# Extra TensorE products in the last batch of a cross-attention stage

### What is the reference?

```python
# x (16, 224, 512), context (16, 750, 384), 16 heads of 32
q = (x @ Wq).reshape(B, N, HEADS, hd).transpose(0, 2, 1, 3)
k = (context @ Wk).reshape(B, M, HEADS, hd).transpose(0, 2, 1, 3)
v = (context @ Wv).reshape(B, M, HEADS, hd).transpose(0, 2, 1, 3)
scores = jnp.einsum('bhid,bhjd->bhij', q, k) * scale
scores = jnp.where(context_mask[:, None, None, :], scores, max_neg)
attn = jax.nn.softmax(scores, axis=-1)
out = jnp.einsum('bhij,bhjd->bhid', attn, v)
return out.transpose(0, 2, 1, 3).reshape(B, N, DIM) @ Wo
```

### What was edited?

A helper issues products of a 128x128 and a 128x256 part of the query weights into the PSUM bank of a unit that comes next, waiting for that bank as the unit would; nothing reads them, and the unit overwrites them. It is called in the last batch only, in its third and fourth head groups, and once behind them: 3 + 6 + 6 products in the third group, 7 + 5 in each of three steps of the fourth, 5 ahead of the tail, 56 in all.

```diff
+                    def throwaway(u, k):
+
+                        o = bank(u)
+                        for _ in range(k):
+                            pe.matmul(o[:, 0:256], wq[0][:, 0, 0:P], wq[0][:, 1, 0:256], start=True, stop=True)
+
                     def body(b, first, last):
...
                         def first_gap(g, j):
                             n, nxt, ng = t + g, not (last and g == 3), (g + 1) % 4
+                            if last and g == 2 and j == 2:
+                                throwaway(U("M0_2"), 3)
+                            elif last and g == 3 and j < 3:
+                                throwaway(U("M0_3" if j else "M1_3"), 7)
                             if j < 2 and nxt:
...
                         def second_gap(g, j):
                             n, prev, pprev = t + g, not (first and g == 0), not (first and g < 2)
+                            if last and g == 2 and j > 1:
+                                throwaway(U("M0_2" if j == 2 else "M1_3"), 6)
+                            elif last and g == 3 and j < 3:
+                                throwaway(U("M0_3" if j else "M1_3"), 5)
                             if j == 0:
...
                     n, last = 4 * B, lambda name: unit_of(B - 1, name)
+                    throwaway(last("M1_4"), 5)
                     done(last("M0_3"))
                     shifted(n - 1, 3, 0, range(3))
```

### What did one profiled run look like?

One profiled execution on the slowest core, in us unless ns is written; L12 is line 12 of the kernel. 1 busy time (PEld: TensorE's weight loads), 2 busy tenths in 40 slices (PEclk: granted clock), 3 DMA queues, 4 the chain that ended last, 5 costly groups with the idle time before them and its releaser, 6 DMA issues. The chain is left out here.

```text
span 3822.9 us, 85100 instructions
## 1 busy us (share of the span) xinstructions
PE 3649.8 (95%) x28214; PEld 3133.9 (82%) x28214; DVE 2361.8 (62%) x5547; ACT 1732.4 (45%) x4277; POOL 1302.7 (34%) x1385
## 2 busy tenths in 40 slices
PE   7999999999979999999999999759999999999999
PEld 6888888888768888888888888548889898888988
DVE  6788888888846666666666666566443334334343
ACT  4555555454535555555555555313333333333332
POOL 1333333333325555665556666310101101011010
PEclk9999999999989999999999999769999999999999
DMA  4222122222243434444343443223423323233232
GB/s 123 60 55 62 53 62 53 63 54 63 78 122 93 110 103 106 115 109 116 98 111 104 107 116 87 78 58 89 121 78 121 117 81 118 85 112 120 81 106 67
DMA packets 315021, 349.28 MB, mean 91 GB/s; under 512 B 45308, under 2 KB 232036, under 8 KB 314884
## 3 DMA queue, kind: packets, MB, share of 16 engines
q1 hardware_dynamic: 305796, 318.26, 30.4%
q0 software_dynamic: 9088, 29.17, 2.4%
HBM read 183.23 MB, written 38.91 MB: 58 GB/s over the span
## 5 line engine op out<-in xcount | busy, mean ns | idle before, releaser
L1605 DVE TENSOR_REDUCE x_mx<-x_psS 112x1 f32<-112x752 f32 x512 | 479.7, 937 | 387.0 <-PE x_psS L1158 383.0
L2396 DVE TENSOR_TENSOR hid<-e_psU,act_g 128x280 f32<-128x280 f32 x256 | 115.1, 450 | 670.6 <-PE e_psU L34 670.6
L1440 ACT ACTIVATE x_pt<-x_psE 125x448 f32<-125x448 f32 x768 | 389.5, 542 | 229.8 <-PE x_psE L1170 220.4
L1029 POOL TENSOR_TENSOR part<-x_pt 125x448 f32<-125x448 f32 x255 | 292.4, 1147 | 511.1 <-ACT x_pt L1440 502.1
L2020 POOL DMA_INDIRECT out<-ex_y,sidx x40 | 41.4, 1034 | 1042.0 <-DVE ex_y L2430 1034.3
L611 POOL TENSOR_TENSOR qks<-qks,cos 128x448 f32<-128x448 f32 x128 | 147.7, 1154 | 679.6 <-DMA qks<-qk 679.6
L2176 ACT ACTIVATE act_g<-e_psG 128x280 f32<-128x280 f32 x256 | 103.7, 405 | 466.4 <-PE e_psG L34 465.5
L32 PE MATMUL e_psG<-ex_hi,g_hi 128*128 128x280 f32 x1024 | 303.8, 297 | 9.6 <-issue 9.6
L1158 PE MATMUL x_psS<-k_st,q_st 97*112 97x376 f32 x1024 | 287.3, 362 | 23.1 <-DMA k_st<-mk 14.9
L32 PE MATMUL pj<-xT_hi,win_hi 128*128 128x224 f32 x1024 | 302.9, 296 | 1.4 <-DVE xT_lo L651 1.3
L34 PE MATMUL e_psG<-ex_hi,g_lo 128*128 128x280 f32 x1024 | 299.2, 292 | 0.0
(11 more groups left out here) (299 smaller groups left out, 10887.6 us busy)
## 6 DMA issues: line engine op xcount, KB each, us to landing
k_st<-kT SPq DMA_DIRECT2D x768, 93.8 KB, 2.2
raw_g<-in_L_ffn_wg SPq DMA_DIRECT2D x128, 256.0 KB, 2.9
raw_u<-in_L_ffn_wu SPq DMA_DIRECT2D x128, 256.0 KB, 2.8
raw_d<-in_L_ffn_wd SPq DMA_DIRECT2D x128, 256.0 KB, 2.8
qks<-qk SPq DMA_DIRECT2D x512, 56.0 KB, 2.0
q_st<-qT SPq DMA_DIRECT2D x384, 56.0 KB, 2.0
ctxt<-in_ctx SPq DMA_DIRECT2D x16, 1125.0 KB
xt<-in_x SPq DMA_DIRECT2D x16, 448.0 KB, 3.7
```

Of the source, the lines that this page charges most:

```text
L1029: pool.tensor_tensor(part[:], pt[j][:, 0, :], pt[j][:, 1, :], ALU.add).then_inc(parted, 1)
L1440: act.activation(pt[j][:, i, :], psE[(j + i) % 2][0:KR, 0:2 * T], ACT.Exp, scale=XD ** -0.5).then_inc(exp_done, 1)
L1605: dve.tensor_reduce(mx[:, j, h:h + 1], psS[0:HT, :, 0:376], AX.XY, ALU.max).then_inc(s_taken, 1)
L2396: dve.tensor_tensor(h[i][:, halves[s]], psU[:, 0:CH], act_g[i][:, halves[s]], ALU.mult).then_inc(S["mul"], 1)
```

### How long did it take before?

| what | value |
|---|---|
| median of 3 runs | 3820.38 us (3818.23 to 3829.71) |
| the profiled execution: its own time | 3824.65 us |
| its span in the trace | 3822.9 us |
| TensorE busy (share of the span) | 3649.8 us (95%) |
| VectorE busy | 2361.8 us (62%) |
| ScalarE busy | 1732.4 us (45%) |
| GpSimd busy | 1302.7 us (34%) |
| mean granted TensorE clock | 0.978 |

### Faster or slower?

The edit hardly moved the run time (-0.2%).

The kernel with the change took 3811.91 us (median of 14 runs, 3805.43 to 3822.88) against 3818.24 us before (14 runs, 3814.74 to 3829.71). The ratio is 0.998 with a 95% interval of 0.9972 to 0.9988, that is 4.6 to 10.7 us less, 7.6 us at its middle.

The account below looks back on a forecast made before the run. TensorE and VectorE were taken to set the pace in the last batch, with TensorE's clock falling in gaps. Clock gains of 5.3 us less 2.3 us for products gave 3 us less: 3817.4 us, range 3811 to 3823.

Parts of the forecast that it names:

- 5.3 us won by the clock in the last batch: Last batch, third and fourth head groups: holding the granted clock was to gain 2.7 us and 2.6 us.
- 2.3 us paid for the products: Products that do not fit their gaps: about 1.0 us in the fourth group, 0.7 ahead of the values, 0.6 for the last 5.
- The experts begin that much earlier and keep their length.: Experts, behind the last batch: they were to start 3 us earlier and take as long as before.
- 2.7 - 0.7: Third group's end: 2.7 us gained with the values and the work 2415.5 to 2418.8; 0.7 paid for 6 products.
- 2.6 - 1.0: Fourth group: full-clock steps and values were to gain 2.6 us; products overfilling gaps were to cost about 1.0 us.
- lost 0.6 us as forecast: Behind the fourth group: the last 5 products were to cost 0.6 us.
- the price of the products in the fourth group: 7 products (0.81 us) in a 0.48 us gap, three times, were to cost about 1.0 us.
- the low stretch near the end stays: Last batch's end: low clock from 2450 to 2456 us was to stay, as nothing fills idle time from 2444 to 2448.
- not twice: Last batch before the change: the granted clock was said to fall from 1.00 to 0.50 twice before the cross-attention ends.
- the bank waits cost nothing: New products' waits for PSUM banks: no cost, as each bank's former unit is two or three units old.
- the way to the slower side: Fourth group: clock falls at about 2430 us despite the fills, 12 products take 2.8 us a step, giving 3825 us; slower 0.03.

### Why was the prediction partly wrong?

The forecast was 3817.4 us, 3 us less than before: 5.3 us won by the clock in the last batch, 2.3 us paid for the products. Measured were 7.6 us less (4.6 to 10.7).

**The step that failed** is "The experts begin that much earlier and keep their length." They did not keep it: from their first product to the end they took 1276.2 us before and 1271.2 us after. By the traces this is the larger part of the gain (5.0 us, against 4.0 in the last batch), and it has nothing to do with what the new products compute. They are 112 TensorE instructions ahead of the expert loop in the program. At the two places where that loop jumps back to its start, TensorE waited 5.1 and 4.5 us before, for nothing that the profile shows ("issue"), and about 0.4 us each after; VectorE's own lateness there, which now shows, gave back 4.1 us in all. Two runs show the cause. With 112 wait instructions in TensorE's idle time in the routing and no new product, the kernel before became 8.8 us faster (interval 5.4 to 12.2). With the change kept and the loop pushed on to 256 instructions behind its old place, the waits came back (4.7 and 4.4 us) and the gain shrank to 3.8 us. Products cut to 8 columns, with the same number of instructions and a clock as low as before in the last batch's third and fourth groups, still gave 5.3 us (1.9 to 8.4). The main cause of the measured outcome is thus the place of the loop's code, with the clock in the last batch as the second; that both count is shown, while their order rests on the middles and the traces, as the intervals of the times overlap.

Part of what the place costs is clock too. Behind a wait of 5.1 us the granted clock fell to 0.50, and the expert loop's first products took 0.57 and 0.43 us, where the first took 0.37 us at full clock. In traces with the same short waits, the stretch from the experts' first product to the end took 1267.4 and 1267.6 us where the clock fell behind neither jump and 1271.2 where it fell behind both, so one such fall cost about 2 us. In the two traces compared for the change it fell behind both jumps before and after, and their difference of 5.0 us is that of the waits (9.6 to 4.8 us).

The Trainium skill, in "Runtime: NRT & Kernel Launch", section "Instruction fetch mechanics", says that TensorE's instruction buffer holds 2048 instructions and is refilled in blocks of 256 (16 KiB), and that a taken branch whose target is not in the current window of two blocks makes the engine wait until the block is fetched. The traces agree as far as they reach: the profile of the kernel before has a queue for instructions with packets of some 16 KB (89 packets, 1.46 MB), the loop body has 2,640 matmuls and weight loads, the waits stand where it jumps back, and a shift of 256 left them at 4.4 to 4.7 us while shifts of 30, 82 and 112 brought them to at most 0.6, 2.0 and 0.6 us. The experts' short inner loops, of 128 matmuls and as many weight loads, show no such wait. That the waits are fetches of instructions is inferred, since no row shows which block arrived when; and why the old place is the worst of those tried was not settled.

**The clock was right in mechanism and undersized in its net.** Forecast was a net 3 us. Measured were 4.0 us in the last batch's end (58.0 to 54.0 us), and 3.8 us (0.8 to 7.3) in the run with the change and the loop's old waits. By parts, the end of the third group gained 2.2 us (10.94 to 8.73; forecast 2.7 - 0.7), the fourth group 2.4 us (18.42 to 16.02; forecast 2.6 - 1.0), and the part behind, with the last five products, lost 0.6 us as forecast. What was held too high is the price of the products in the fourth group: seven in a 0.48 us gap were put at 0.33 us a step, and a step grew from 3.46 to 3.57 us, 0.11 us, since VectorE's maximum sets the step. The gains were sized well: the values went from 4.34 to 2.48 us, and the fourth group's slow step from 4.54 to 3.54 us.

**The parts do not simply add.** With the third group's 15 products alone the last batch's end took 55.8 us, with the other 41 alone 56.2 us, against 58.0 with none and 54.0 with all, and 2.2 + 1.8 = 4.0 looks as if they did. But the agreement is luck: with the 15 alone the third group gained its 2.2 us, the fourth lost 1.4 us to a longer low stretch (19.85 us against 18.42), and the part behind was 1.5 us shorter. That last part took from 25.0 to 31.0 us in the seven traces, as the low stretch in it was longer, shorter or missing.

**Right too**: the low stretch near the end stays (now 2453 to 2460 us, where TensorE had 1.98 us of work in the 4 us ahead of it); with it the clock of the kernel before fell three times before the cross-attention ended, not twice. Right are also that the bank waits cost nothing and that the way to the slower side, the clock falling in the fourth group in spite of the fill, was unlikely: it did not come about.

The measured whole, 7.6 us, lies below the sum of the loop alone (8.8) and the clock alone (3.8), but its interval (4.6 to 10.7) and theirs are too wide to say that the two take from each other.

### What carries over to other kernels?

A change that adds or removes instructions also moves all the code behind it. When a long loop stands further on (here 2,640 matmuls and weight loads in its body), read the waits for "issue" where it jumps back, before and after, and test the place by itself with as many idle wait instructions, before a gain is credited to what the change computes. Gaps that let the clock fall can be filled with products at little cost where another engine sets the step (0.11 us for a step of twelve products here). What a fill is worth has to be read part by part, since lifting one low stretch can lengthen the next (18.4 to 19.9 us here).

### What did the runs show of the hardware?

The wait on TensorE where the expert loop jumps back (its back edges) depends on where the loop's code stands: 5.1 and 4.5 us at its place before, 4.7 and 4.4 us 256 instructions later, at most 0.6 us with 30 or 112, 1.6 and 2.0 us with 82. VectorE has such a wait too: once TensorE does not stall, it starts its first product of the round after 6.37 us of "issue", and TensorE waits up to 2.3 us for it (1.5 to 2.3 us with the loop 30 or 112 instructions later, 1.0 us and less with 82).

A wait instruction on a semaphore long reached is not free. With 144 such waits, 72 instructions, put ahead of the experts' first transposes, TensorE stood idle for 7.2 us, and what ended that was no event ("issue"); an estimate from it is 0.1 us for each instruction. Most of it was hidden: in the kernel before TensorE idles 5.3 us there for a DMA, and the stretch to the experts' first product did not grow (76.2 us against 76.6).

```profile
2535.02 1.09 PE L2079 MATMUL e_psT<-r_ident,xg 128*128 128x128 f32 x4 [7.22 <-issue]
```

Products of 8 columns in the same gaps did not keep the clock from falling (values of 4.25 us); those of 256 columns did (2.48 us).
